# Attention mask added to the scores by four products of a 64x64 identity instead of two of a 128x128 one

**Profile.** One profiled execution on the slowest core, in us unless ns is written; L12 is line 12 of the kernel. 1 busy time (PEld: TensorE's weight loads), 2 busy tenths in 40 slices (PEclk: granted clock), 3 DMA queues, 4 the chain that ended last, 5 costly groups with the idle time before them and its releaser, 6 DMA issues. The chain is left out here.

```text
span 1658.6 us, 42935 instructions
## 1 busy us (share of the span) xinstructions
PE 1455.9 (88%) x14872; PEld 1103.4 (67%) x14872; DVE 1149.2 (69%) x2380; ACT 1141.2 (69%) x3509; POOL 952.9 (57%) x838
## 2 busy tenths in 40 slices
PE   4669999999999999945869578999999999999984
PEld 2557777777777777724857356777777777777762
DVE  7996777777777777625745598777777777777752
ACT  2558888888888888831235256888888888888872
POOL 3456777777777777710000156777777777777761
PEclk8799999999999999975979789999999999999998
DMA  5111111111111111100000111111111111111111
GB/s 206 24 38 37 44 44 45 44 43 44 43 43 43 43 43 41 36 15 0 0 1 0 23 30 45 44 43 43 43 43 43 43 43 43 43 43 43 38 29 66
DMA packets 94277, 67.46 MB, mean 41 GB/s; under 512 B 73232, under 2 KB 73360, under 8 KB 94096
## 3 DMA queue, kind: packets, MB, share of 16 engines
q1 hardware_dynamic: 94224, 66.76, 15.6%
HBM read 7.34 MB, written 2.10 MB: 6 GB/s over the span
## 5 line engine op out<-in xcount | busy, mean ns | idle before, releaser
L1228 POOL TENSOR_TENSOR rot<-t,rot 128x512 f32<-128x512 f32 x256 | 327.4, 1279 | 189.8 <-DVE rot L1026 189.8
L1237 POOL TENSOR_TENSOR rot<-rot,rn 128x1024 f32<-128x1024 f32 x128 | 244.6, 1911 | 295.3 <-DVE rn L1045 288.6
L905 ACT ACTIVATE pr<-ps,nmax 128x128 f32<-128x128 f32 x1024 | 361.7, 379 | 67.0 <-DVE nmax L1065 67.0
L1255 POOL TENSOR_TENSOR pr<-pr,rs 128x512 f32<-128x512 f32 x256 | 261.3, 1042 | 94.2 <-DVE rs L1101 94.2
L1023 DVE TENSOR_TENSOR t<-ps,ropeL 128x512 f32<-128x512 f32 x256 | 175.5, 686 | 80.1 <-ACT sq L912 72.2
L679 PE MATMUL ps<-h2T,w 128*128 128x512 f32 (+1 forms) x384 | 211.1, 647 | 16.4 <-ACT h2T L948 6.6
L691 PE MATMUL ps<-wqkv_hi,hT_hi 128*128 (+1 forms) x384 | 200.8, 523 | 26.8 <-DVE rot L1026 15.4
L905 ACT ACTIVATION_READ_ACCUMULATOR pr<-ps,nmax 128x1 f32 x1024 | 222.8, 218 | 0.0
L1065 DVE TENSOR_REDUCE nmax<-ps 128x8 f32<-128x1024 f32 x128 | 156.3, 1221 | 62.4 <-PE ps L755 62.1
L820 PE MATMUL ps<-pT,Vm 128*64 128x64 f32 x2048 | 136.5, 231 | 45.1 <-DVE pT L1050 40.9
L1026 DVE TENSOR_TENSOR rot<-ps,ropeL 128x512 f32<-128x512 f32 x256 | 174.4, 681 | 0.0
(11 more groups left out here) (150 smaller groups left out, 2899.3 us busy)
## 6 DMA issues: line engine op xcount, KB each, us to landing
Vm<-Vs SPq DMA_DIRECT2D x224, 128.0 KB, 2.3
w<-w1all SPq DMA_DIRECT2D x32, 341.0 KB, 2.6
yst<-Y SPq DMA_DIRECT2D x32, 128.0 KB
h<-Y SPq DMA_DIRECT2D x32, 128.0 KB
yst<-Y SPq DMA_DIRECT2D x32, 112.0 KB
h<-Y SPq DMA_DIRECT2D x32, 112.0 KB
out<-X SPq DMA_DIRECT2D x8, 256.0 KB, 2.0
Y<-in_wqkv SPq DMA_DIRECT2D x2, 768.0 KB, 7.7
```

The source lines that it names most:

```text
L905: e = nc.scalar.activation(pr[:, ts % 2, b, :], bS[h][:, pair * P:(pair + 1) * P], ACT.Exp, bias=nmax[:, 4 * h + pair:4 * h + pair + 1], a ...
L1228: nc.gpsimd.tensor_tensor(rot[:, s, n, :], t1[:, n, :, :].rearrange("p h d -> p (h d)"), rot[:, s, n, :], ALU.add).then_inc(added[n], 1)
L1237: nc.gpsimd.tensor_tensor(both, both, rn[:, tn // 2, (tn % 2) * 2 * HEADS:(tn % 2 + 1) * 2 * HEADS] .unsqueeze(2).to_broadcast([P, 2 * HEA ...
L1255: nc.gpsimd.tensor_tensor(p4, p4, rs[:, 4 * b:4 * b + 4].unsqueeze(2).to_broadcast([P, 4, P]), ALU.mult).then_inc(pn_done, 1)
```

**Old kernel.**

| what | value |
|---|---|
| median of 3 runs | 1660.19 us (1652.91 to 1663.8) |
| the profiled execution's own time | 1660.39 us |
| span of its profile, mean granted TensorE clock | 1658.6 us, 0.949 |
| TensorE busy, matmuls (PE) | 1455.9 us, 88% |
| TensorE busy, weight loads (PEld) | 1103.4 us, 67% |
| VectorE (DVE), ScalarE (ACT), GpSimd (POOL) busy | 1149.2, 1141.2, 952.9 us |
| score products, line 755 | 4096 records, mean 275 ns |

**Computes.**

```python
def _layer(x, ...):                       # run for 2 layers, in each of the 2 transformers
    qkv = shift_token(x) @ wqkv
    ...                                   # l2norm, scales, rotary positions
    i = bt[:, :, None]                    # token of the query
    j = btk[:, None, :]                   # 128 keys: the window before and its own
    mask = (i < j) | (i > j + WINDOW) | (j == -1)
    sim = jnp.einsum('bhwid,bhwjd->bhwij', bq, bk)
    sim = jnp.where(mask, -jnp.finfo(sim.dtype).max, sim)
    attn = jax.nn.softmax(sim, axis=-1)
    ...                                   # attn @ v, output projection, residual, gated MLP
```

**Change tried.** The two products of each tile become four, over halves of the contraction rows and halves of the output rows. A semaphore increment (`masks_begun`, on which nothing waits) is added ahead of them. The second mask tile, for the first window of a sequence, gets its extra masked columns in all 128 rows, and is chosen for the first window alone.

```diff
-    mask[0:WINDOW, 1, :, :] += np.where(c < WINDOW, MASKED, 0.0)[:, None, :]
+    mask[:, 1, :, :] += np.where(c < WINDOW, MASKED, 0.0)[:, None, :]
...
-        scores_begun = sem("scores_begun")
+        scores_begun, masks_begun = sem("scores_begun"), sem("masks_begun")
...
                         wait(pe, exp_done, 2 * gS_)
-                        for b in range(2):
-                            nc.tensor.matmul(bS[b], eyeb[:, :], mask[:, 1 if s == 2 else 0, :], start=True, stop=False,
-                                             skip_group_check=True)
+                        pe.sem_inc(masks_begun, 1)
+                        for w in range(2):
+                            for h in range(2):
+                                head, toks = slice(h * DH, (h + 1) * DH), slice(w * WINDOW, (w + 1) * WINDOW)
+                                nc.tensor.matmul(bS[h][toks, :], eyeb[head, head], mask[head, 1 if s == 2 and w == 0 else 0, :],
+                                                 start=True, stop=False, skip_group_check=True)
                         pe.wait_ge(qT_evac, gS_ + 1)
                         pe.wait_ge(kT_evac, gS_ + 1)
                         pe.sem_inc(scores_begun, 1)
```

**Outcome.** Faster: a run takes 1.2% less time than it did.

| kernel | median | range of its runs | ratio to before, 95% interval |
|---|---|---|---|
| before | 1660.19 us | 1652.91 to 1663.80 | |
| changed | 1638.66 us | 1633.45 to 1643.10 | 0.9877 [0.9853, 0.9901] |
| changed, run again beside others | 1637.69 us | 1632.66 to 1640.57 | 0.9877 [0.9824, 0.9929] |

The account below looks back on a forecast made before the run. TensorE was taken to set the pace where the change acts. About 0.2 us a tile over 128 tiles gave 26 us, of which three quarters, 20 us, were taken: 1640 us, range 1626 to 1663 us.

Parts of the forecast that it names:

- TensorE sets the pace where the masks are: Between hidden layer and scores: TensorE's instructions follow with hardly a gap, so time taken out there leaves the loop.
- Four quarters run nearly at once, because the score products do: Mask products: four quarters overlap like the scores (34 ns against 133 ns), taking about 0.23 us, not 0.44.
- The old masks cost 0.44 us and the change of shape 0.09: First mask to first score, 0.53 us: two full-array products about 0.44, change to 64x64 products some 0.09.
- The 0.09 us for the change of shape moves ahead of the masks and is paid once; the added increment costs nothing: Ahead of the masks: 0.09 us paid once, as before; only the slower case had the increment open a second gap.
- 0.2 us a tile saved: Mask products of each tile: about 0.2 us saved; 128 tiles give 26 us.
- The scores do not wait for their inputs: Start of the scores in the steady part: q copy ends at 305.71, scores start at 306.48, so no wait.
- A quarter is lost, to TensorE's wait for the copied probabilities and to fill and drain: Whole loop: three quarters of 26 us arrive, 20 us; TensorE waits at line 820 (7.0 us of 450) and in fill and drain.

**Why the prediction was right, and which step missed.**

The kernel became 21.5 us faster, 1660.2 to 1638.7 us, ratio 0.9877 [0.9853, 0.9901]; 1640 us had been forecast, in 1626 to 1663.

The main cause is that the four 64x64 products run at the same time. Two full products of 512 columns, one after the other, and the change of array shape took 0.53 us from first mask to first score product; four quarters take 0.24 us, and each starts about 3 ns after the one before it. The change of shape, 0.09 us, has moved ahead of the masks, so a tile gains 0.20 to 0.25 us where TensorE sets the pace. Two runs support it. With four products of 128x64, each over all contraction rows, they ran in two rounds, this time was 0.55 us and the kernel took 1664.6 us. With the four quarters issued twice it was 0.456 us, so a round of four costs 0.216 us, as much as the 0.216 us between the starts of the two full products before.

- *TensorE sets the pace where the masks are.* Right for three tiles of four: stretches of 2.49, 2.35 and 2.35 us became 2.23, 2.10 and 2.15. In the third it holds just so far: the scores' start had 0.345 us of room after the copy of q and now has the 0.145 us at which the fourth tile is held, so this tile would gain nothing from still shorter masks.
- *Four quarters run nearly at once, because the score products do (34 ns a record against 133 ns for full-array ones).* Right. Both figures are durations that include the last record's latency; the starts give 32 and 124 ns, the same ratio. Reading a price from another instruction of the same shape and order was the strongest step.
- *The old masks cost 0.44 us and the change of shape 0.09.* The forecast's own 0.23 us a product makes 0.46, not 0.44. The records have 0.216 us between the starts of the two and 0.309 from the second to the first score, which gives 0.43 and 0.09.
- *The 0.09 us for the change of shape moves ahead of the masks and is paid once; the added increment costs nothing.* Right: the stretch from the MLP product to the first mask grew from 0.93 to 1.02 us, and no second gap opened between masks and scores. The Trainium skill, TensorEngine Tiling (Array Packing), Key Properties, says that changing the tiling mode drains the engine, which fits the 0.09 us. In the 128x64 run the shape changed twice and both gaps were there.
- *0.2 us a tile saved.* A little low for the first two tiles of a unit, which gained 0.25: the scores behind the masks also ran in 0.97 to 0.99 instead of 1.035 us.
- *The scores do not wait for their inputs.* This step missed. It was read from one tile, the first of a unit, in which the copy of q had ended 0.77 us before the scores. In the fourth tile of each unit the copy ends only 0.14 us ahead of them, before and after, and the tile gained 0.009 us. With the old products put back in this tile alone the steady unit stayed at 40.45 us.
- *A quarter is lost, to TensorE's wait for the copied probabilities and to fill and drain.* The size came out, the reasons only in part. That wait did not grow (7.0 us before, 6.9 after, from 200 to 650 us). Fill and drain do lose: of the fifteen steps from unit to unit in the first transformer, the first two and the last took 143.0 us before and 143.2 after; in the second 127.8 and 125.5. The fourth tile, a quarter of all, stood in no term. That the total agrees all the same is luck, as the next paragraph shows.

The four tiles give 0.25 + 0.25 + 0.20 + 0.01 = 0.71 us a unit. Over the twelve steady steps of each transformer the profiles show 8.9 and 6.0 us, 14.9 together. A late start of TensorE after the loop's branch, 0.3 us in 10 passes of the second loop, took back 3.0 us in that execution. Why it comes is open: the same kernel profiled again showed 0.1 us of it, and a kernel with instructions added between the loops showed none. So some 15 of the 21.5 us are traced to the masks. The other 6 or 7 are not. In the two profiles the parts outside the steady loops became shorter too, most of all one: the stretch between the transformers, without any mask, took 253.2 us before and 245.9 after, with a granted clock of 0.81 and 0.85, and 245.5 us in the kernel with the 128x64 products, which gained nothing. Why it was longer in the profile before is open.

The lost tile cannot simply be had. With ScalarE's copies moved ahead of its squares there, mask to score fell from 0.615 to 0.240 us, but VectorE then waited for the squares (2.38 us a unit instead of 0.88), TensorE for VectorE (13.3 instead of 5.7 us from 200 to 550 us), and the kernel took 1654.4 us.

**What to carry to other kernels.**

Two products on the full array that only add a block-periodic pattern can become four quarter products in the price of one. Here successive products fell on different quarters, and the following work was in quarters too, so that the change of shape was paid once; another order of the quarters was not tried. To size such a saving, look at every tile position of the loop, not one: compare in each when the last input of the next instruction lands, for where a wait ends there already, a faster instruction ahead of it gains nothing. Count the steady passes apart from fill and drain. Before removing such a wait by reordering another engine, look for who waits for what is moved back.

**What was not expected of the hardware.**

- The score products behind quarter-shaped masks ran 0.06 us faster (32 records in 0.974 instead of 1.035 us) when their inputs were there in time, and not when they started 0.145 us after the copy of q. Behind 128x64 masks they took 1.035 us even with the copy 0.9 us ahead. No run says why.
- The same loop code, with the same work, started up to 0.3 us later on TensorE after its branch in some loops and executions; where the profile lists it, it is as "issue", and no run here says what it is.
- Between the transformers, for the same work (1027 and 1029 matmul records), the granted clock was 0.81 in the profile before and 0.85 in the one after, and the stretch took 253.2 and 245.9 us. The pair of profiles alone would have overstated the change by a quarter, 26.9 us for the 21.5 of the medians.
